# A graph-network kernel whose product stage takes one operand of each wide vector product from PSUM

**Profiler page.** The page is one execution under the profiler, slowest core; times in us unless marked ns, Lnnn a source line. Parts: engine busy times, 40 slices in busy tenths (PEclk is TensorE's granted clock), DMA queues, the critical chain, the costliest instruction groups (busy, mean ns, idle before and its releaser), DMA issues. The chain is left out here.

```text
span 8346.5 us, 126872 instructions
## 1 busy us (share of the span) xinstructions
PE 7125.3 (85%) x39386; PEld 5923.1 (71%) x39387; DVE 4887.8 (59%) x8091; ACT 3997.9 (48%) x7572; POOL 3699.2 (44%) x3516
## 2 busy tenths in 40 slices
PE   5999996999998999987888888888888888888884
PEld 3666664888876888876777777777777777777774
DVE  8999995333334333346555555555555555555556
ACT  4999995666665666653222222222222222222224
POOL 2111110000001000015777777777777777777774
PEclk9999998999999999998777777777777778777776
DMA  3666666555545555544222222222222222222223
GB/s 74 140 141 135 143 135 162 146 145 145 146 122 156 146 146 144 145 140 128 75 76 75 75 75 76 75 75 76 75 75 76 75 75 75 76 75 75 75 70 101
DMA packets 623441, 884.05 MB, mean 106 GB/s; under 512 B 197341, under 2 KB 511164, under 8 KB 616912
## 3 DMA queue, kind: packets, MB, share of 16 engines
q1 hardware_dynamic: 496126, 496.93, 21.4%
q0 software_dynamic: 114320, 377.25, 19.2%
q10 hardware_dynamic: 12738, 6.40, 0.3%
HBM read 684.41 MB, written 195.81 MB: 105 GB/s over the span
## 5 line engine op out<-in xcount | busy, mean ns | idle before, releaser
L1469 POOL DMA_INDIRECT t_rows<-table,t_ends x3224 | 3371.2, 1046 | 1009.0 <-issue 966.4
L909 ACT ACTIVATE c_wide_act<-c_raw 128x1024 fp32r<-128x1024 uint8 (+1 forms) x1400 | 1458.0, 1044 | 648.3 <-PE c_sums L980 641.3
L1570 PEld LDWEIGHTS t_sums<-t_hot,t_msg_ad 128*128 128x128 f32 x6464 | 993.2, 240 | 1075.2 <-issue 1073.7
L1570 PE MATMUL t_sums<-t_hot,t_msg_ad 128*128 x6464 | 1031.8, 327 | 791.0 <-DVE t_hot L1658 791.0
L961 DVE CAST c_wide_dve<-c_raw 128x1024 fp32r<-128x1024 uint8 (+1 forms) x1400 | 770.6, 552 | 1354.0 <-PE c_sums L980 1353.9
L980 PE MATMUL c_sums<-c_wide_act,c_parts 128*128 128x512 f32 (+1 forms) x5600 | 1487.2, 388 | 68.2 <-DVE c_parts L945 60.2
L1481 ACT ACTIVATE t_scal_t<-t_turned 128x512 f32<-128x512 f32 x403 | 240.6, 597 | 2509.6 <-PE t_turned L1529 2509.6
L1623 DVE TENSOR_TENSOR t_ge<-t_rows,t_attrs 128x768 f32<-128x768 f32 x403 | 386.2, 958 | 1695.6 <-DMA t_rows<-table,t_ends 1520.2
L980 PEld LDWEIGHTS c_sums<-c_wide_act,c_parts 128*128 128x128 f32 x5600 | 1046.0, 189 | 289.0 <-issue 78.2
L980 PE MATMUL c_sums<-c_wide_dve,c_parts 128*128 128x512 f32 (+1 forms) x4200 | 1171.3, 387 | 0.0
L677 ACT ACTIVATE a_a_sb<-a_sums 128x784 bf16<-128x784 f32 x1568 | 1140.6, 942 | 24.6 <-PE a_sums L645 24.2
(11 more groups left out here) (196 smaller groups left out, 6152.8 us busy)
## 6 DMA issues: line engine op xcount, KB each, us to landing
c_raw<-a_dram SPq DMA_DIRECT2D x672, 448.0 KB, 3.5
a_dram<-a_a_sb POOLq DMA_DIRECT2D x49, 3136.0 KB, 18.2
t_scal<-in_edge_attr SPq DMA_DIRECT2D x403, 256.0 KB
t_rows<-table,t_ends POOLq DMA_INDIRECT x3224
t_ends<-in_edges SPq DMA_DIRECT2D x403, 8.0 KB
t_attrs<-in_edge_attr SPq DMA_DIRECT2D x403, 16.0 KB
c_raw<-a_dram SPq DMA_DIRECT2D x28, 224.0 KB, 2.5
table<-n_out SPq DMA_DIRECT2D x24, 256.0 KB, 2.3
```

What stands on the lines that cost most here:

```text
L909: act.activation(to, of, ACT.Copy).then_inc(act_wide, 1)
L1469: pool.indirect_dma_start(out=rows[:, slot, t, :], out_offset=None, in_=table, in_offset=bass.IndirectOffsetOnAxis(ap=ends[:, slot, t:t + ...
L1570: pe.matmul(sums[:, of, 0:WIDE], msg_ad[:, slot % 2, t, :], hot[:, of, t, :], start=t == 0, stop=t == T - 1)
```

**Timings so far.**

- median of 3 runs: 8349.3 us (8346.68 to 8353.33)
- the profiled execution, its own time: 8348.33 us
- its span in the trace: 8346.5 us
- PE busy: 7125.3 us (85%)
- DVE busy: 4887.8 us (59%)
- ACT busy: 3997.9 us (48%)
- POOL busy: 3699.2 us (44%)
- mean granted TensorE clock: 0.87

**Reference program.**

```python
h = SILU_NORM * silu(edge_scalars @ (W_fc1 / 8.0))
weight = h @ (W_fc2 / 8.0)
f0, f1 = fctp_scalar(x0, x1, node_attr, W_l1_0, W_l1_1, MUL)
g0 = f0[edge_src]
g1 = f1[edge_src]
e0 = edge_attr[:, :1]
e1 = edge_attr[:, 1:]
wA, wC, wD, wB = (weight[:, :MUL], weight[:, MUL:2 * MUL], weight[:, 2 * MUL:3 * MUL], weight[:, 3 * MUL:])
outA = wA * g0 * e0
outB = wB * einsum('euk,ek->eu', g1, e1) / SQRT3
outC = (wC * g0)[..., None] * e1[:, None, :]
outD = wD[..., None] * g1 * e0[..., None]
mA, mB, mC, mD = (segment_sum(out, edge_dst) * inv ...)
```

**Patch.** The edge vectors `e1` are copied for each group by VectorE into a PSUM bank (`edge`), and the products that read them read that copy. The column numbers used for the one-hot matrix are copied once into the same bank. ScalarE scales the first 64 weight columns in place in PSUM, and the SBUF tile `ad` goes away. The product with three components of `g0` and `e1` (`g0e`, 768 elements a partition) is replaced by `cg`, weight times `g0` (256 elements), and the C message is `cg` times `e1`. To free a bank, `layer1` and `turned` become one bank, so that the next transposition waits for the SiLU that read the layer before. VectorE's waits for rows and for `ad_ready` stand behind the copy of `e1` and ahead of the first wide product.

```diff
--- before.py
+++ after.py
@@ -1408,8 +1408,7 @@
         rows = sb("rows", [P, SLOTS, T, D])
         scal_t = sb("scal_t", [P, T // 2 * P])
         hidden = sb("hidden", [P, T // 2 * P])
-        ad = sb("ad", [P, 2, T, 2 * MUL])
-        g0e = sb("g0e", [P, T, 3, MUL])
+        cg = sb("cg", [P, T, MUL])
         ge = sb("ge", [P, T, 3, MUL])
         dot = sb("dot", [P, T, MUL])
         msg_ad = sb("msg_ad", [P, 2, T, D])
@@ -1417,8 +1416,10 @@
         rel = sb("rel", [P, T])
         hot = sb("hot", [P, 2, T, WIDE])
         sums = ps("sums", (P, 2, 512))
-        turned = ps("turned")
-        layer1 = ps("layer1")
+        layer1 = turned = ps("turned")
+        edge = ps("edge")
+        e1 = edge[:, 0:3 * T].rearrange("p (t k) -> p t k", k=3)
+        columns = edge[:, P:P + WIDE]
         weight = [ps(f"weight{i}", (P, T, 4 * MUL)) for i in range(2)]
         loaded = [sem(f"loaded{i}") for i in range(SLOTS)]
         rows_landed = [sem(f"rows_landed{i}") for i in range(SLOTS)]
@@ -1492,8 +1493,8 @@
                         act.wait_ge(msg_ready, g - 1)
                     act.wait_ge(weight_ready, g + 1)
                     for t in range(T):
-                        mul = act.activation(ad[:, slot % 2, t], weight[slot % 2][:, t, 0:2 * MUL], ACT.Copy,
-                                             scale=attrs[:, slot, t, 0:1])
+                        ad = weight[slot % 2][:, t, 0:2 * MUL]
+                        mul = act.activation(ad, ad, ACT.Copy, scale=attrs[:, slot, t, 0:1])
                     mul.then_inc(ad_ready, 1)
 
 
@@ -1524,7 +1525,7 @@
                 def turn(g, slot, r):
                     pe.wait_ge(loaded[slot], r * 48 + 48)
                     if later(g, 1):
-                        pe.wait_ge(scal_t_ready, g)
+                        pe.wait_ge(hidden_ready, g)
                     for j in range(T // 2):
                         mm = pe.transpose(turned[:, j * P:(j + 1) * P], scal[:, slot, j * P:(j + 1) * P],
                                           c.ident[:])
@@ -1532,8 +1533,6 @@
 
                 def layer_1(g):
                     pe.wait_ge(scal_t_ready, g + 1)
-                    if later(g, 1):
-                        pe.wait_ge(hidden_ready, g)
                     pe.matmul(layer1[:], c.w_fc1[:], scal_t[:], start=True, stop=True).then_inc(layer1_ready, 1)
 
                 def layer_2(g, b):
@@ -1580,7 +1579,8 @@
             @block.vector
             def _(dve):
                 dve.memset(acc[:], 0.0)
-                dve.memset(sums[:], 0.0).then_inc(cleared, 1)
+                dve.memset(sums[:], 0.0)
+                dve.tensor_copy(columns, c.iota[:, 0:WIDE]).then_inc(cleared, 1)
                 dve.wait_ge(cleared, 1)
                 visits = dve.alloc_register("t_dve_visits")
                 rels = dve.alloc_register("t_dve_rels")
@@ -1594,7 +1594,7 @@
                 dve.reg_mov(before, LAST)
                 dve.reg_mov(side, 0)
                 dve.reg_mov(side_before, 1)
-                LINKS = 4
+                LINKS = 5
                 flat = acc[:].rearrange("p k b n -> p k (b n)")
 
                 def add_sums():
@@ -1609,36 +1609,35 @@
                 def messages(g, slot, r):
                     b = slot % 2
                     w = weight[b]
-                    e0 = attrs[:, slot, :, 0:1]
-                    e1 = attrs[:, slot, :, 1:4]
+                    ad = w[:, :, 0:2 * MUL]
                     g0 = rows[:, slot, :, 0:MUL]
                     g1 = rows[:, slot, :, MUL:D].rearrange("p t (k u) -> p t k u", k=3)
                     base = g * LINKS
                     wide = [P, T, 3, MUL]
                     dve.wait_ge(loaded[slot], r * 48 + 48)
-                    dve.wait_ge(rows_landed[slot], r * (16 * T) + 16 * T)
                     if later(g, 1):
                         dve.wait_ge(msg_ready, g)
-
+                    dve.tensor_copy(e1, attrs[:, slot, :, 1:4]).then_inc(chain_sem, 1)
+                    dve.wait_ge(rows_landed[slot], r * (16 * T) + 16 * T)
+                    dve.wait_ge(ad_ready, g + 1)
+                    dve.wait_ge(chain_sem, base + 1)
                     dve.tensor_tensor(ge[:], g1, e1[:, :, :, None].to_broadcast(wide), ALU.mult
                                       ).then_inc(chain_sem, 1)
 
-                    dve.tensor_tensor(g0e[:], g0[:, :, None, :].to_broadcast(wide),
-                                      e1[:, :, :, None].to_broadcast(wide), ALU.mult).then_inc(chain_sem, 1)
-
-                    dve.wait_ge(ad_ready, g + 1)
+                    dve.tensor_tensor(cg[:], w[:, :, 2 * MUL:3 * MUL], g0, ALU.mult).then_inc(chain_sem, 1)
                     dve.tensor_tensor(msg_ad[:, b, :, MUL:D].rearrange("p t (k u) -> p t k u", k=3),
-                                      ad[:, b, :, None, MUL:2 * MUL].to_broadcast(wide), g1, ALU.mult)
-                    dve.tensor_tensor(msg_ad[:, b, :, 0:MUL], ad[:, b, :, 0:MUL], g0, ALU.mult
+                                      ad[:, :, None, MUL:2 * MUL].to_broadcast(wide), g1, ALU.mult)
+                    dve.tensor_tensor(msg_ad[:, b, :, 0:MUL], ad[:, :, 0:MUL], g0, ALU.mult
                                       ).then_inc(chain_sem, 1)
                     bounds.load_next(g, slot)
-                    dve.wait_ge(chain_sem, base + 3)
+                    dve.wait_ge(chain_sem, base + 4)
                     dve.tensor_reduce(dot[:], ge[:].rearrange("p t k u -> p t u k"), AX.X, ALU.add
                                       ).then_inc(chain_sem, 1)
 
                     dve.tensor_tensor(msg_bc[:, b, :, MUL:D].rearrange("p t (k u) -> p t k u", k=3),
-                                      w[:, :, None, 2 * MUL:3 * MUL].to_broadcast(wide), g0e[:], ALU.mult)
-                    dve.wait_ge(chain_sem, base + 4)
+                                      cg[:, :, None, :].to_broadcast(wide),
+                                      e1[:, :, :, None].to_broadcast(wide), ALU.mult)
+                    dve.wait_ge(chain_sem, base + 5)
 
                     dve.tensor_tensor(msg_bc[:, b, :, 0:MUL], w[:, :, 3 * MUL:4 * MUL], dot[:], ALU.mult
                                       ).then_inc(msg_ready, 1)
@@ -1655,7 +1654,7 @@
                         to = dve.snap(side, min_val=0, max_val=1)
 
                         dve.wait_ge(rel_ready, rels)
-                        dve.tensor_tensor(hot[:, to], c.iota[:, None, 0:WIDE].to_broadcast([P, T, WIDE]),
+                        dve.tensor_tensor(hot[:, to], columns[:, None, :].to_broadcast([P, T, WIDE]),
                                           rel[:, :, None].to_broadcast([P, T, WIDE]), ALU.is_equal
                                           ).then_inc(hot_ready, 1)
                         add_sums()
```

**After the run.** Faster: a run takes 4.0% less time than it did.

The changed kernel takes 8015.5 us (median, 8013.9 to 8018.2), the kernel before 8350.2 us beside it: ratio 0.9601, 95% interval 0.9589 to 0.9613, 334.7 us less. The forecast was 8022 us, in a range of 7995 to 8085 us.

What follows compares the result with a forecast made beforehand. The prediction took GpSimd's back-to-back gathers to bound the product stage, with TensorE having slack. Every gather at 0.944 us saves 328 us, so 8349 - 328 = 8021 us; it predicted 8022 us, range 7995 to 8085 us.

Steps and rivals of the forecast that it cites:

- the pitch of a group: Product stage: eight gathers, about 8 x (1.046 + 0.30) = 10.8 us, falling to 8 x (0.944 + 0.30) = 9.95 us.
- one held and one unheld gather: GpSimd timeline: the gather at 6212.25, 0.50 us late under a two-SBUF product; that at 6215.24, 0.94 us, weights from PSUM.
- The sum: Product stage: if every gather takes 0.944 us, 3224 x (1.046 - 0.944) = 328 us saved, all on the path.
- The forecast's way to a slower kernel: Product stage: VectorE's traffic stretches gathers, nothing saved, TensorE passes the pitch by 0.2 us a group: about 8430 us; slower 0.03.
- a walk through the durations: C messages ungrouped alone: before trace's durations under the hold rule give four held gathers a group instead of two, about 8550 us.

**Why the prediction was right.**

**The cause.** The product stage is paced by GpSimd, which issues 3,224 row gathers back to back. In the kernel before, two gathers in each group of eight started while VectorE ran a product with both inputs in SBUF, and each waited for that product to end: 0.34 us in the first (rows times edge vectors) and 0.49 us in the other (scaled weights times rows), 0.83 us a group. After the change no VectorE product in the stage reads two SBUF tensors, all gathers take 0.94 to 0.96 us, and their busy time falls from 3371.2 to 3041.9 us. That is 329.3 us of a fall of 330.1 us between the two profiled executions. It is shown to be the operand's place and not VectorE's work: two wide products more a group, put into VectorE's idle time, left 8014.9 us when they read one operand from PSUM and made it 8162.4 us when they read both from SBUF (one execution of each).

Over eight kernels with quite different VectorE work, the profiled time less the gathers' busy time is the same within 8.1 us:

| kernel | profiled time, us | gathers busy, us | difference, us |
|---|---|---|---|
| before | 8348.3 | 3371.2 | 4977.1 |
| weights in place alone | 8351.3 | 3377.4 | 4973.9 |
| whole change, two idle-time products more, SBUF operand | 8162.4 | 3193.4 | 4969.0 |
| C messages ungrouped alone | 8149.8 | 3175.4 | 4974.4 |
| weights in place and column numbers in PSUM | 8128.9 | 3153.6 | 4975.3 |
| whole change, C messages grouped again | 8023.0 | 3049.8 | 4973.2 |
| whole change | 8018.2 | 3041.9 | 4976.3 |
| whole change, two idle-time products more, PSUM operand | 8014.9 | 3042.3 | 4972.6 |

**The bound.** The forecast said that GpSimd sets the pitch of a group and that the 0.30 us between two gathers is fixed. It held: the idle time between gathers was 1009.0 us before and 1009.2 us after.

**The mechanism.** The forecast read the stretched gathers as GpSimd held out of SBUF while VectorE reads two SBUF operands, from one held and one unheld gather. That was a thin basis: the two gathers also met products of different lengths (768 and 256 elements a partition), and the pair could not tell length from place. The whole trace and the runs bear the reading out: in the kernel before, of 2,219 gathers from 4400 to 7400 us, all 554 that started under such a product were held and none of the other 1,665; in the changed kernel 705 gathers started under a product of 768 elements with one operand in PSUM, and none was held. The Trainium skill states this rule on its page "SBUF — State Buffer", section "Who interferes with whom": a VectorE instruction with two SBUF inputs contends with a GpSimd instruction that reads SBUF, and one with at most one SBUF input, outside VectorE's 2-port modes, does not. The trace agrees on both halves (554 of 554 and 0 of 1,665), if the gather counts as such an instruction; its list of row numbers lies in SBUF, but no run here shows that reading this list is what needs the port. The same section tells of a probe in which a VectorE product did not stall DMA, and infers as the reason that such a product takes only the read side and that making descriptors needs the write side. Here gathers issued by GpSimd were held by such products, for 0.34 and 0.49 us on average, and for them the measurement decides.

**The size.** The sum took 3224 gathers times the difference of mean and median (1.046 and 0.944 us), 328 us; 329.3 us were measured. That short cut was safe only because the change removed every product that could hold a gather: the unheld duration was then the median, as only a quarter of the gathers had been held.

**TensorE.** The forecast gave it 8.8 us of a pitch of 9.95 us and had it fit. It was busy 341 us of 400 (8.5 us of a pitch of 9.94), still waiting for the one-hot matrix, 58.9 us in 400, and its mean granted clock rose from 0.79 to 0.82 rather than falling. The shared bank and the in-place scaling cost nothing that shows: the time outside the gathers was 4976.3 us after and 4977.1 us before. ScalarE's scaling of one tile even took 302 ns instead of 329.

**The other side.** The forecast's way to a slower kernel, that the stretch comes from VectorE's traffic as such, did not come about: with the product of 768 elements put back into the changed kernel (operand in PSUM) it took 8014.6 us, with TensorE busy 338 us of 400.

**What the forecast did not see.** It said nothing on the parts, and they do not add up. With the weights in place alone the kernel took 8352.4 us against 8333.0 us: the hold of 0.49 us vanished, but the later gathers came earlier, one a group met the one-hot comparison (0.40 us, never met before), and the hold in the first product grew to 0.46 us. With the column numbers in PSUM as well it took 8124.6 us against 8339.3 us. Ungrouping the C messages alone gave 8146.9 us against 8333.0 us, where a walk through the durations had forecast 8550 us, and inside the whole change it gave nothing that the runs can tell (ratio 0.9601 with it, 0.9611 without). What each part is worth depends on where the gathers fall; the total with all such products gone does not.

**What to carry to other kernels.**

Where GpSimd's gathers set the pace, compare the median and the mean of their durations: if the mean is higher, lay GpSimd's timeline beside VectorE's and see under which instructions the long ones start. Products with both tensors in SBUF are the suspects; moving one operand of each to PSUM frees the gathers, and the gain is the count times mean less median if all such products go and fewer than half of the gathers had been held. With only some moved, gathers shift onto the ones that are left, so a part tried alone can show nothing and still be needed.

**What the runs showed of the hardware that was not expected.**

- The hold is decided in the first hundredths of a microsecond of a gather. A product that began 0.51 us after a gather's start did not touch it, and one of 256 elements that began 0.01 us ahead of it, with the C messages ungrouped alone, did not either, but took 0.46 us itself instead of 0.42. Who is first seems to win. In two other kernels 16 gathers began 0 to 0.03 us after a product of 768 elements with two SBUF inputs, and 14 of these products took 0.98 to 1.02 us instead of 0.95 to 0.96; with one operand in PSUM 73 products met a gather in the same way, and none took over 0.96 us.
- A group locks itself into step: in the kernel before, the same two gathers of each group of eight (the third and the fourth) were held, in all of the groups from 4400 to 7400 us. Shifts of 0.1 to 0.3 us in the landing of the rows (the first product began 3.36 us after the group's last gather in one kernel, 3.00 in another) moved the cost of a hold by up to 0.2 us a group. What shifts the landing stays open.
- The granted clock of TensorE did not follow its busy time in one direction. From 6000 to 6400 us its mean was 0.79 with 328 us busy in the kernel before and 0.82 with 341 us in the changed one, but 0.77 with 346 us in the kernel with the C messages ungrouped alone. What sets it here stays open.
